# Masking and taking the row maximum of a score tile: two wide VectorE instructions, or four narrow fused ones after a memset

### What does this kernel compute?

```python
x = x + self_attention(layernorm(x))      # 8 heads of 64, keys i-63..i, rope
x = x + cross_attention(layernorm(x), ctx)# 16 heads of 64, causal
x = x + ffn(layernorm(x))                 # 256 -> 1024 -> 256, ternary weights
# in both attentions, per sequence and head (128 x 128 scores):
attn = jnp.where(mask, scores, -jnp.inf)
attn = jax.nn.softmax(attn, axis=-1)
out = attn @ v
```

### What was edited?

For every tile VectorE now writes a small memset into a new tile `held`, which nothing reads, and then runs four `tensor_tensor_reduce` of 128x128, one per head. Each adds scores and mask, multiplies by -1, stores that as the probabilities' raw input, and keeps the running minimum as its second output, which is the negated row maximum. The reduction no longer waits for the mask, and there is one semaphore in place of two. Exp reads the negated scores with scale -1 and waits for `masked`. In the last group of phase A the four tiles are done in a row, where two reductions came later before.

```diff
+        held = sb("held", [P, 4])
...
-                act.wait_ge(ph.maxed, i * ph.T + t + 1)
+                act.wait_ge(ph.masked, i * ph.T + t + 1)
                 for h in range(TH):
                     p = prob[:, t % 4, h * P:(h + 1) * P]
-                    last = nc.scalar.activation(p, p, ACT.Exp, bias=mx[:, t % 4, h:h + 1],
+                    last = nc.scalar.activation(p, p, ACT.Exp, bias=mx[:, t % 4, h:h + 1], scale=-1.0,
                                                 accum_out=sm[:, t % 4, h:h + 1])
...
             def mask_max(ph, i, t):
-                mask(ph, i, t)
-                neg_max(ph, i, t)
+                dve.wait_ge(ph.s_ready, ph.scored(i, t))
+                wait_if(dve, ph.transposed, i * ph.W + t // 2 - 1)
+                nc.vector.memset(held[:, t % 4:t % 4 + 1], 0.0)
+                bank, masks = (ps_a[t], mask_w) if ph is A else (ps_s[t % 2], mask_c)
+                for h in range(TH):
+                    last = nc.vector.tensor_tensor_reduce(prob[:, t % 4, h * P:(h + 1) * P], bank[:, h * P:(h + 1) * P],
+                                                          masks[:, h, :], -1.0, 3.0e38, ALU.add, ALU.min,
+                                                          mx[:, t % 4, h:h + 1])
+                last.then_inc(ph.masked, 1)
...
             mask_max(A, i, 0)
             mask_max(A, i, 1)
-            mask(A, i, 2)
-            mask(A, i, 3)
+            mask_max(A, i, 2)
+            mask_max(A, i, 3)
             resid(A, i - 2, ps_p[1])
             recip(A, i, 0)
             o_lo(A, i - 1, 0)
-            neg_max(A, i, 2)
-            neg_max(A, i, 3)
```

### What does the profiler show before the change?

The page is one execution under the profiler, slowest core; times in us unless marked ns, Lnnn a source line. Parts: engine busy times, 40 slices in busy tenths (PEclk is TensorE's granted clock), DMA queues, the critical chain, the costliest instruction groups (busy, mean ns, idle before and its releaser), DMA issues.

```text
span 556.3 us, 14224 instructions
## 1 busy us (share of the span) xinstructions
PE 514.7 (93%) x5238; PEld 462.6 (83%) x5238; DVE 383.4 (69%) x821; ACT 364.4 (66%) x1148; POOL 249.9 (45%) x246
## 2 busy tenths in 40 slices
PE   7778999999999999999999999999999999997875
PEld 7667878887889798888899899899899899876764
DVE  5678789888963656689776576577667675663654
ACT  4165667566665697976785786796596677676431
POOL 3675685668553232221561461371372354243420
PEclk9989999999999999999999999999999999998988
DMA  8401101110110130000000000000020000000001
GB/s 280 141 2 39 39 3 39 38 38 0 41 58 2 40 132 2 2 21 1 2 21 2 1 20 2 1 19 0 0 75 0 19 1 0 19 2 1 19 1 38
DMA packets 11148, 16.13 MB, mean 29 GB/s; under 512 B 736, under 2 KB 9184, under 8 KB 11104
## 3 DMA queue, kind: packets, MB, share of 16 engines
q1 hardware_dynamic: 11104, 15.54, 8.6%
HBM read 13.44 MB, written 2.10 MB: 28 GB/s over the span
## 4 chain that ended last, share of the span: by engine, by line
PE 63%; POOL 11%; DVE 10%; issue 9%; ACT 4%; DMA 1%; SPq 0%; POOLq 0%; DVEq 0%; ACTq 0%
PE ps_p L372 9%; PE ps_p L373 7%; PE ps_p L374 7%; PE ps_o L396 6%; PE ps_s L506 5%; POOL ropec L1444 5%; PE ps_t L407 4%; ACT prob L810 3%; PE ps_x L372 3%; PE ps_x L374 3%; PE ps_x L373 3%; POOL prob L1437 3%; PE ps_p L522 3%; PE ps_p L523 2%; PE ps_p L531 2%
## 5 line engine op out<-in xcount | busy, mean ns | idle before, releaser
L810 ACT ACTIVATE prob<-prob,mx 128x128 f32<-128x128 f32 x384 | 148.8, 391 | 45.0 <-DVE mx L1108 45.0
L1437 POOL TENSOR_TENSOR prob<-prob,rc 128x512 f32<-128x512 f32 x96 | 99.3, 1040 | 121.8 <-DVE rc L1124 115.6
L810 ACT ACTIVATION_READ_ACCUMULATOR prob<-prob,mx 128x1 f32 x384 | 72.7, 189 | 0.0
L1108 DVE TENSOR_REDUCE mx<-prob 128x4 f32<-128x512 f32 x96 | 65.8, 687 | 3.2
L798 ACT ACTIVATE probT<-ps_t 128x512 f32<-128x512 f32 x96 | 51.8, 591 | 15.3 <-PE ps_t L407 14.9
L1444 POOL TENSOR_TENSOR ropec<-ropec,ropes 128x256 f32<-128x256 f32 x64 | 47.2, 760 | 6.0 <-DVE ropes L1145 6.0
L1104 DVE TENSOR_TENSOR prob<-ps_s,mask_c 128x512 f32<-128x512 f32 x64 | 43.8, 684 | 7.5 <-PE ps_s L506 7.5
L1510 POOL TENSOR_TENSOR grstd<-gvareps,neghalf 128x1 f32<-128x1 f32 x16 | 8.9, 554 | 88.6 <-DVE gvareps L1309 88.6
L1128 DVE TENSOR_TENSOR ol<-ps_o,oh 128x512 fp32r<-128x512 f32 x48 | 32.7, 682 | 18.9 <-ACT oh L798 18.9
L1124 DVE RECIPROCAL rc<-sm 128x4 f32<-128x4 f32 x96 | 16.4, 173 | 40.9 <-ACT prob L810 40.6
L372 PE MATMUL ps_p<-xh,w1h 128*128 128x256 f32 x128 | 38.0, 297 | 4.5 <-DVE ropes L1145 3.4
(11 more groups left out here) (154 smaller groups left out, 1709.5 us busy)
## 6 DMA issues: line engine op xcount, KB each, us to landing
stage<-wx SPq DMA_DIRECT2D x8, 512.0 KB, 3.4
craw<-ctxT SPq DMA_DIRECT2D x8, 256.0 KB, 2.7
out<-x_sb SPq DMA_DIRECT2D x8, 256.0 KB, 2.1
x_sb<-x SPq DMA_DIRECT2D x1, 1536.0 KB, 11.3
w1raw<-wqkv SPq DMA_DIRECT2D x2, 512.0 KB, 6.9
fraw<-wfcT SPq DMA_DIRECT2D x1, 1024.0 KB, 5.0
fraw<-wprojT SPq DMA_DIRECT2D x1, 1024.0 KB, 7.6
x_sb<-x SPq DMA_DIRECT2D x2, 256.0 KB, 4.7
```

The lines of the kernel that those rows point to most:

```text
L810: last = nc.scalar.activation(p, p, ACT.Exp, bias=mx[:, t % 4, h:h + 1], accum_out=sm[:, t % 4, h:h + 1])
L1108: nc.vector.tensor_reduce(mx[:, t % 4, :], four(prob[:, t % 4, :]), AX_X, ALU.max, negate=True).then_inc(ph.maxed, 1)
L1437: tt(p, p, bcast(rc[:, t % 4, :], P), ALU.mult).then_inc(ph.normed, 1)
```

### What were the times without the change?

| | before |
|---|---|
| time, median of 3 runs | 558.39 us (558.27 to 558.52) |
| time of the profiled execution | 558.12 us, span 556.3 us |
| busy: TensorE, VectorE, ScalarE, GpSimd | 514.7, 383.4, 364.4, 249.9 us |
| mean granted TensorE clock | 0.988 of full speed |
| chain that ended last | PE 63%, POOL 11%, DVE 10%, issue 9%, ACT 4% |
| row maximum, L1108 | 96 instructions, mean 687 ns |
| mask, L1104, causal tiles | 64 instructions, mean 684 ns |
| exp, L810, one head | 384 instructions, mean 391 ns |
| ScalarE's read of its row-sum accumulator, L810 | 384 instructions, mean 189 ns |

### What did the forecast say?

VectorE reaches the end only through TensorE's waits, and TensorE is nearly full. Only phase A's 32 tiles count: 7 us saved, half showing, 558.4 - 3.6 = 554.8 us, range 550.8 to 560.0.

### What happened to the run time?

The kernel now needs 1.5% less time.

The changed kernel took 549.86 us (median of 4 runs, 549.63 to 550.87), against 558.45 us for the kernel before beside it (4 runs, 558.27 to 558.92). The ratio is 0.9848, 95% interval 0.9831 to 0.9865: 8.6 us faster. The profiled execution after took 550.87 us, span 549.0 us. The mean granted TensorE clock was 0.988 in the profiled execution before and in three of the four runs after, so the clock doesn't make the difference.

The account below looks back on a forecast made before the run.

Parts of the forecast that it names:

- the cross-attention phase: Phase B, 250 to 500 us: TensorE busy 248.96 of 250 us, so a shorter or longer VectorE queue changes next to nothing.
- The cost of a tile: VectorE's queue: 4 x 0.26 + 0.06 = 1.10 us for the new tile against 1.33, some 0.23 us less per tile.
- that side case: VectorE's tile if no accumulator read is needed: 0.86 us a tile, gain 7 to 8 us, about 551 us.
- the half: Phase A, 32 tiles: of 7 us saved in VectorE's queue, half comes back at the end, 3.6 us.
- The 7.6 us of waits for rope products: Phase A: TensorE waits 7.6 us for VectorE's rope products, counted in the 13 us of waits behind masks and maxima.
- The strongest way to a slower kernel: VectorE's accumulator read drains the pipe at 189 ns: 1.62 us a tile, about 564 us; slower by over 0.2%: 0.22.

### Why the gain was foreseen and came out at more than twice the size

**The main cause of the 8.6 us (558.45 to 549.86 us) is a shorter VectorE queue in self-attention.** Four fused instructions fill 0.86 us of it where mask and maximum filled 1.33. With a filler that fills the queue again behind each self-attention tile (1.36 us a tile), the steady step was 18.95 us, against 18.01 with the change and 18.83 before, the kernel took 556.0 us, and TensorE's wait for GpSimd's normalised probabilities was back at 4.3 us in four steps, against 1.3 with the change and 4.2 before. The maxima were early in that run, so their earliness isn't the main cause. With the same filler ahead of the tile, which made them late as well, the step was 19.12 us, and from the first self-attention steps to the load of the feed-forward weights it took 148.2 us, against 146.6 with the filler behind, 139.9 with the change and 147.9 before. So the queue is worth 6.7 of the 8.0 us gained there, and up to 1.5 may belong to the earlier maxima or the earlier release of the bank. The queue is the main cause: every reciprocal, rope product and output split behind a tile starts sooner, GpSimd follows, and TensorE waits less.

**Where it sits: right in the large, and one term was wrongly put at nothing.** The forecast gave the cross-attention phase next to nothing, because TensorE was busy 248.96 of 250 us in a stretch of it. From the load of the feed-forward weights to the first store, 220 us, the change gained 0.4 us. With the fused tile in self-attention alone the kernel took 551.9 us, with it in cross-attention alone 556.2. The second number is the miss: about 2.1 us of gain where the forecast had none. The first four cross-attention tiles are masked while self-attention still ends, and there TensorE did wait, 0.45 and 0.51 us behind VectorE's output split; both waits vanished with the change and came back when cross-attention kept the old instructions. They and the 0.3 us further on do not make up all of the 2.1 us, and the rest stays unplaced. The boundary of a full stretch was drawn by the name of the phase, not by TensorE's idle time.

**The cost of a tile: this is the step that failed first.** The forecast took 0.20 us for 128 columns plus 0.06 for a read of the accumulator in series plus 0.06 for the memset, 1.10 us a tile, 0.23 less than before. Measured are starts 0.21 us apart and 0.86 us a tile, 0.47 less, twice the saving. The 0.20 us taken from the 512- and 256-column instructions was right. The read exists and takes 83 ns, but the next instruction starts with it and not behind it, and the memset fits in as well. Of the 0.47 us some 0.13 is a gap that the old pair had: its maximum started 0.73 us after the mask that it reads, where the next independent instruction of 512 columns follows after 0.60. The forecast had priced a tile without a read at 0.86 us and at 551 us in all; that side case was what happened in effect on VectorE. What the Trainium skill says bears on both terms. Its page "Vector Engine (DVE) Microarchitecture Reference", section "5.2 Measured stream behaviour on trn2", gives 1.0417 ns a column plus about 75 ns an instruction for built-in operations; an estimate from that is 0.208 us for 128 columns. The trace agrees with 0.21. Its page "VectorE: DVE Perf Modes", section "Two Vector instructions with no wait between them", says that an operation which also writes out its accumulator is two instructions, the main one and a read; the trace agrees, with 384 reads beside the 384 fused instructions.

**How much of it shows: about half, as forecast, but the half was a guess.** The forecast let half of the self-attention saving through, since TensorE is nearly full and some waits end elsewhere; no number stood behind the half. Measured is 0.82 us a step of the 1.88 that four tiles save (4 x 0.47), 44%. A hard floor of TensorE's work doesn't explain it: with half the filler the step was 18.50 us, in the middle, so the gain went in proportion. Of the 1.88 us some 0.93 is seen to go into VectorE's own wait for TensorE at the residual sum (0.37 us before, 1.30 after). And TensorE meets two waits for the probabilities in a step, one fed by tiles 0 and 1, one by tiles 2 and 3; it seems that time lost at one lets VectorE catch up before the other. The filler on the first pair alone cost 0.60 us a step, on the second pair alone 0.78, on all four 0.94. That reading of the sum rests on three traces, one of each kernel, and on TensorE's waits in them. The 7.6 us of waits for rope products, which the forecast counted in, lie ahead of the steady steps; they fell to 4.9 us, and what that brought to the end was not tried apart.

**A part of the sum that was missing: the last self-attention group.** It was counted as a group like the others. With the old instructions and order put back in that group alone, 1.6 us of the stretch up to the weight load were lost, double a steady step, because TensorE there waited 1.16 us for ScalarE's copy of a projection, which stands behind exp in ScalarE's order, and 0.20 us for the residual sum. With the new order but a filler behind each tile, the wait for the copy was gone and the one for the residual sum was 1.6 us, and with half the filler 0.7 us. So both count: the order (maxima of tiles 2 and 3 no longer behind the residual sum) moves the wait, and the shorter queue takes it away. This group and the change of phases together gained 3.72 us in the trace, as much as four and a half steady steps.

**The strongest way to a slower kernel didn't come.** It wanted an accumulator read on VectorE that costs what ScalarE's does, 189 ns, and holds up the next instruction, and came to 564 us. VectorE's read took 83 ns and delayed nothing.

The whole adds up roughly: 6.4 us with self-attention alone and 2.1 to 2.9 with cross-attention alone (by medians and by ratio, against the kernel before beside them, 558.34 us), to 8.6 together. The forecast had 3.6 and nothing. With the size of a tile right, its own method (32 tiles x 0.47 x one half) gives 7.5 us for self-attention, somewhat above the 6.4 measured, and 550.9 us in all. The measured 549.86 us is still below that, by the term that was put at nothing. That 550.9 comes so close is in part luck: one term is too large and the other is missing.

### What carries over to other kernels?

Price a narrower instruction by the distance between starts on the same engine, and take a second part that a fused operation brings (here an accumulator read) as overlapped or in series as two cases with a chance each; this one choice was worth a factor of two in the saving. Ask where TensorE is idle, not which phase has a name: shorten the queue there, and look at the change of phases on its own. When an engine's queue shortens, put a filler of the same length back behind the result: if the time comes back, the queue was the cause, and if not, the earlier result is the first suspect.

### What did the runs show of the hardware that was not expected?

- The read of VectorE's accumulator (83 ns, 128x1) overlaps the next fused instruction wholly: pitch 0.21 us for 128 columns with a PSUM and a 16-bit SBUF input. ScalarE's exp of 128 columns with the same kind of read has a pitch of 0.39 us (84.77 to 85.17 us in the kernel before is 0.40, then 0.39).
- A memset of one column behind a fused instruction starts 0.03 us after it (83.48 and 83.51 us) and costs the queue nothing that the timeline shows: that tile with its memset fills 0.85 us (83.48 to 84.33), four times 0.21.
- The granted TensorE clock was 1.00 from 44 to 470 us in all ten traces and lower only at the ends. The ten times of the kernel with the filler behind the tile lie between 553.6 us (mean 0.994) and 559.3 us (0.982), so a comparison to 1 us needs lengths from inside the kernel.
- Fewer instructions isn't what counted: VectorE went from 821 to 1493 instructions and its busy sum fell by 40 us.
